# A retention and mixture-of-experts layer with the orders of all engines and all PSUM banks laid out anew

### Which function is being tuned?

```python
def layer(x):
    h = layernorm(x)
    q, k = rotary(h @ Wq.T), rotary(h @ Wk.T)          # 4 heads of 32
    v, g = h @ Wv.T, h @ Wg.T                          # 4 heads of 64
    scores = (q * 32**-0.5 @ k.T) * decay_mask         # causal, gamma_h ** (t - s)
    o = scores @ v
    o = o * rsqrt(mean(o * o, -1) + 1e-5) * g_norm_w * silu(g)
    x = x + o @ Wo.T
    h = layernorm(x)
    comb = top-2 of softmax(h @ gate_w.T), renormalized
    y = sum_e comb[e] * (silu(h @ up_w[e] + up_b[e]) @ down_w[e] + down_b[e])
    return x + y + silu(h @ sh_up_w + sh_up_b) @ sh_down_w + sh_down_b
```

### Which lines change?

Nothing that is computed changes. The lists of all five engines are in another order, and nearly every entry of `PLACE` names another bank. On the sync engine the third `widen` comes ahead of the first store. Some cores of the diff:

```diff
             widen(0)
             widen(1)
+            widen(2)
             store(0)
-            widen(2)
             store(1)
...
 # VectorE, end of its list
...
-            add_attention(3, 0)
-            stats2(3, 0)
-            state(3, 1)
-            add_attention(3, 1)
-            result(1)
             gating(2, 6)
...
+            x2_lo(3, 1)
             route_a(3)
             rank(3)
+            gating(2, 7)
+            gating(2, 8)
             route_b(3)
+            result(0)
+            result(1)
             mix(3, 0)
+            state(3, 1)
             mix(3, 1)
...
 # TensorE, retention
...
-            after(v_sb, 1, 0)
-            qk_t(1, 0)
-            after(sg, 1, 0)
-            state_add(1, 0)
             after(ogr, 0, 0)
             scores(0, 1)
...
+            scores(1, 0)
+            after(qkt, 1, 1)
+            state_add(1, 0)
+            after(qkt, 2, 0)
+            state_add(1, 1)
+            after(rparts, 2, 1)
+            state_add(2, 0)
+            after(sg, 2, 1)
+            proj_out(0, 0)
             attend(1, 0)
...
+            scores(2, 0)
+            after(sg, 3, 1)
             state_add(2, 1)
+            after(rparts, 3, 1)
+            state_add(3, 0)
...
 # TensorE, groups 1 and 2: up_proj spread between down_proj
...
-            y_t(0)
-            down_proj(1, 2)
             down_proj(1, 3)
             down_proj(1, 4)
+            after(ogr, 3, 1)
+            comb_t(2)
+            after(xl2, 3, 0)
+            up_proj(2, 2)
             down_proj(1, 5)
             down_proj(1, 6)
             down_proj(1, 7)
+            after(hid, 2, 2)
+            out_t(3, 1)
+            up_proj(2, 3)
             down_proj(1, 8)
-            after(hid, 2, 8)
+            after(hid, 2, 3)
+            proj_out(3, 1)
             down_proj(2, 0)
+            after(x1, 3, 1)
+            up_proj(2, 4)
+            up_proj(2, 5)
             down_proj(2, 1)
...
 # TensorE, end of its list
...
+            down_last(3, 0)
+            after(outs, 0)
+            state_add(3, 1)
+            after(outs, 1)
+            comb_t(3)
             up_proj(3, 2)
-            down_last(3, 0)
             down_last(3, 1)
...
```

More of the change, by code:

```diff
@@ L467, in _ @@
             low_experts()
+            rstd1(3)
+            square_eps(1, 0)
             rms(0, 0)
             normalize_out(0, 0)
-            square_eps(1, 0)
             low_x(4)
-            rstd1(3)
             rstd1(4)
@@ L477, in _ @@
             rstd2(0, 0)
+            square_eps(2, 0)
             rms(1, 0)
             normalize_out(1, 0)
-            square_eps(2, 0)
             rstd2(0, 1)
-            square_eps(2, 1)
             rms(1, 1)
             normalize_out(1, 1)
+            square_eps(2, 1)
             rstd2(1, 0)
+            square_eps(3, 0)
             rms(2, 0)
-            square_eps(3, 0)
             normalize_out(2, 0)
             rstd2(1, 1)
+            rms(2, 1)
+            square_eps(3, 1)
+            normalize_out(2, 1)
             rstd2(2, 0)
[L491 to L494, removed]
             rms(3, 0)
             normalize_out(3, 0)
+            rstd2(2, 1)
+            rstd2(3, 0)
             rms(3, 1)
             normalize_out(3, 1)
-            rstd2(3, 0)
             rstd2(3, 1)
@@ L617, in _ @@
             split_w(2)
+            x1_hi(1)
             split_w(1)
-            x1_hi(1)
+            x1_hi(2)
             gates(0, 0)
+            qk_sb(0, 0)
+            gates(0, 1)
             values(0, 0)
-            x1_hi(2)
-            gates(0, 1)
+            x1_hi(3)
             values(0, 1)
-            qk_sb(0, 0)
-            x1_hi(3)
             split_experts()
@@ L629, in _ @@
             values(1, 0)
+            values(1, 1)
             squares(0, 0)
+            split_biases()
             gates(1, 0)
             gates(1, 1)
+            values(2, 0)
             qk_sb(1, 0)
-            split_biases()
-            qk_sb(1, 1)
+            gates(2, 0)
             x1_hi(4)
-            values(1, 1)
             squares(0, 1)
             transposed_out(0, 0)
-            values(2, 0)
-            gates(2, 0)
             values(2, 1)
+            qk_sb(1, 1)
+            qk_sb(2, 0)
@@ L643, in _ @@
+            gates(2, 1)
             squares(1, 0)
             values(3, 0)
+            qk_sb(2, 1)
+            gates(3, 0)
             transposed_out(0, 1)
-            gates(2, 1)
             x2_hi(0, 0)
-            gates(3, 0)
-            qk_sb(2, 0)
             squares(1, 1)
             transposed_out(1, 0)
-            qk_sb(2, 1)
             gates(3, 1)
+            values(3, 1)
+            qk_sb(3, 0)
             x2_hi(0, 1)
-            transposed_out(1, 1)
+            squares(2, 0)
@@ L656, in _ @@
+            qk_sb(3, 1)
+            exps(0)
             hidden(0, 0)
-            squares(2, 0)
             hidden(0, 1)
             hidden(0, 2)
+            transposed_out(1, 1)
             hidden(0, 3)
-            qk_sb(3, 0)
-            qk_sb(3, 1)
+            hidden(0, 4)
             x2_hi(1, 0)
+            hidden(0, 5)
             transposed_out(2, 0)
[L665 to L668, removed]
+            comb_rows(0)
             hidden(0, 6)
+            comb_sb(0)
@@ L670, in _ @@
             hidden(0, 7)
             squares(2, 1)
-            comb_rows(0)
-            comb_sb(0)
+            x2_hi(1, 1)
             hidden(0, 8)
-            exps(1)
[L676 to L682, removed]
+            hidden(1, 0)
+            hidden(1, 1)
+            squares(3, 0)
+            transposed_out(2, 1)
+            hidden(1, 2)
@@ L683, in _ @@
+            x2_norm(2, 0)
+            exps(1)
             x2_hi(2, 0)
+            hidden(1, 3)
+            transposed_out(3, 0)
+            hidden(1, 4)
+            comb_rows(1)
             comb_sb(1)
-            comb_rows(1)
             x2_norm(2, 1)
+            hidden(1, 5)
+            hidden(1, 6)
             x2_hi(2, 1)
-            squares(3, 1)
-            transposed_out(3, 0)
-            hidden(1, 3)
+            hidden(1, 7)
+            hidden(1, 8)
+            x2_norm(3, 0)
@@ L691, in _ @@
             exps(2)
             sums(0)
-            hidden(1, 4)
-            hidden(1, 5)
-            transposed_out(3, 1)
[L696 to L703, removed]
+            hidden(2, 0)
+            squares(3, 1)
+            x2_hi(3, 0)
+            hidden(2, 1)
+            comb_rows(2)
+            comb_sb(2)
+            hidden(2, 2)
@@ L706, in _ @@
             hidden(2, 5)
+            x2_norm(3, 1)
+            x2_hi(3, 1)
             hidden(2, 6)
+            exps(3)
             hidden(2, 7)
@@ L710, in _ @@
             sums(1)
[L711 to L716, removed]
             hidden(3, 0)
             hidden(3, 1)
+            sums(2)
+            comb_sb(3)
             hidden(3, 2)
@@ L724, in _ @@
             hidden(3, 7)
-            comb_sb(3)
             hidden(3, 8)
@@ L958, in _ @@
             low_w(2)
+            rotary(0, 0)
+            stats1(0, 1)
+            rotate(0, 0)
             low_w(1)
-            stats1(0, 1)
-            rotary(0, 0)
+            rotary(0, 1)
             stats1(1, 0)
-            rotate(0, 0)
-            rotary(0, 1)
-            state(0, 0)
             rotate(0, 1)
@@ L969, in _ @@
             rotary(1, 0)
[L970 to L978, removed]
             stats1(2, 0)
@@ L981, in _ @@
             stats1(3, 0)
-            stats1(3, 1)
+            state(0, 0)
+            gate_out(0, 0)
+            mean_squares(0, 0)
+            rotate(1, 0)
+            state(0, 1)
+            stats1(3, 1)
+            masked(0, 1)
+            low_biases()
+            rotary(1, 1)
+            rotary(2, 0)
+            rotate(1, 1)
+            rotate(2, 0)
             gate_out(0, 1)
+            rotary(2, 1)
+            masked(1, 0)
             mean_squares(0, 1)
+            state(1, 0)
@@ L985, in _ @@
+            add_attention(0, 0)
             state(1, 1)
-            add_attention(0, 0)
-            masked(1, 0)
             stats2(0, 0)
-            rotary(2, 0)
-            rotary(2, 1)
+            state(2, 0)
+            rotate(2, 1)
+            gate_out(1, 0)
+            mean_squares(1, 0)
+            rotary(3, 0)
             normalize2(0, 0)
[L992 to L995, removed]
             masked(1, 1)
+            rotate(3, 0)
@@ L997, in _ @@
             add_attention(0, 1)
-            state(2, 0)
             x2_lo(0, 0)
             stats2(0, 1)
+            gate_out(1, 1)
+            rotary(3, 1)
+            normalize2(0, 1)
+            masked(2, 0)
+            x2_lo(0, 1)
+            rotate(3, 1)
             mean_squares(1, 1)
-            gate_out(1, 1)
-            normalize2(0, 1)
             state(2, 1)
             add_attention(1, 0)
+            state(3, 0)
             stats2(1, 0)
-            x2_lo(0, 1)
-            masked(2, 0)
@@ L1009, in _ @@
```

(408 more changed lines are left out.)

### What did one profiled run look like?

One profiled execution on the slowest core, in us unless ns is written; L12 is line 12 of the kernel. 1 busy time (PEld: TensorE's weight loads), 2 busy tenths in 40 slices (PEclk: granted clock), 3 DMA queues, 4 the chain that ended last, 5 costly groups with the idle time before them and its releaser, 6 DMA issues.

```text
span 134.4 us, 3547 instructions
## 1 busy us (share of the span) xinstructions
PE 127.1 (95%) x1341; PEld 100.3 (75%) x1341; DVE 103.0 (77%) x314; ACT 68.9 (51%) x136; POOL 50.1 (37%) x78
## 2 busy tenths in 40 slices
PE   5999979999999999999999999999996999999990
PEld 5898968899888888886885495778542844898980
DVE  2499999999958998999998949930524993698961
ACT  3469675773745374656475235897141015627230
POOL 6676967896828348006501625200000051000000
PEclk9999999999999999999999999999999999999997
DMA  4999970000000000000690185000159420000005
GB/s 105 318 371 376 329 277 7 0 7 0 7 0 5 0 0 5 0 5 7 247 375 6 72 334 228 0 0 0 48 135 339 185 78 7 0 0 2 0 5 156
DMA packets 9893, 13.58 MB, mean 101 GB/s; under 512 B 1378, under 2 KB 7036, under 8 KB 9876
## 3 DMA queue, kind: packets, MB, share of 16 engines
q1 hardware_dynamic: 9172, 12.82, 27.4%
q10 hardware_dynamic: 704, 0.52, 1.2%
HBM read 12.25 MB, written 1.10 MB: 99 GB/s over the span
## 4 chain that ended last, share of the span: by engine, by line
PE 80%; DVE 9%; DMA 4%; issue 2%; SPq 1%; POOL 0%; DVEq 0%; ACT 0%; POOLq 0%
PE bM L1287 6%; PE bU L1109 6%; PE bA L1194 6%; PE bU L1287 5%; PE bU L1111 5%; PE bU L1110 5%; PE bU L1213 3%; PE bA L1162 3%; DMA CB<-scratch 3%; PE bU L1154 2%; PE bA L1101 2%; PE bA L1188 2%; DVE RB L761 2%; PE bA L1263 2%; DVE QKR L767 2%
## 5 line engine op out<-in xcount | busy, mean ns | idle before, releaser
L907 DVE TENSOR_TENSOR HG<-CB,HB 128x512 f32<-128x512 f32 x24 | 15.9, 686 | 5.4 <-DMA CB<-scratch 4.2
L423 POOL TENSOR_TENSOR RR<-SS,NHALF 128x8 f32<-128x8 f32 x8 | 13.7, 1719 | 13.2 <-DVE SS L795 13.2
L437 POOL TENSOR_SCALAR VE<-MV 128x2 f32<-128x2 f32 x8 | 2.1, 266 | 40.8 <-DVE MV L820 40.8
L568 ACT ACTIVATE HB<-bU,UB 128x512 f32<-128x512 f32 x19 | 12.8, 687 | 7.8 <-PE bU L1111 4.0
L775 DVE TENSOR_TENSOR SC<-bA,MASK 128x512 f32<-128x512 f32 x16 | 10.3, 682 | 0.2
L1109 PE MATMUL bU<-WH,XH 128*128 128x256 f32 x30 | 9.8, 325 | 0.2 <-POOL XL L418 0.2
L1194 PE MATMUL bA<-V,SC 128*64 128x64 f32 x256 | 9.2, 225 | 0.0
L553 ACT ACTIVATE XN<-X,NM,RS 128x128 f32<-128x128 f32 x8 | 3.5, 485 | 10.4 <-DVE NM L834 10.4
L1287 PE MATMUL bU<-HG,DW 128*128 128x512 f32 x16 | 7.5, 599 | 1.3 <-DVE HG L907 1.3
L1194 PEld LDWEIGHTS bA<-V,SC 128*64 128x64 f32 x256 | 8.1, 138 | 0.6
L430 POOL TENSOR_TENSOR OG<-OGR,RR 128x512 f32<-128x512 f32 x8 | 8.3, 1042 | 0.5
(11 more groups left out here) (248 smaller groups left out, 357.6 us busy)
## 6 DMA issues: line engine op xcount, KB each, us to landing
CB<-scratch SPq DMA_DIRECT2D x12, 512.0 KB, 5.5
ROT<-rotary_tables SPq DMA_DIRECT2D x8, 256.0 KB, 4.6
X<-x SPq DMA_DIRECT2D x8, 128.0 KB, 4.7
out<-OUT SPq DMA_DIRECT2D x7, 128.0 KB, 1.9
CB<-xt SPq DMA_DIRECT2D x3, 256.0 KB, 4.8
UW<-upw SPq DMA_DIRECT2D x1, 576.0 KB, 4.7
DW<-dnw SPq DMA_DIRECT2D x1, 576.0 KB, 4.6
W<-wqkvg ACTq DMA_DIRECT2D x3, 128.0 KB, 3.3
```

Source lines behind the costliest of these rows:

```text
L423: pool.tensor_tensor(RR[:, n], SS[:, n], NHALF[:, 0:2 * H], ALU.pow).then_inc(rr.sem, 1)
L568: act.activation(HB[:, k, :], place("up_proj", g, k), ACT.Silu, bias=UB[:, e:e + 1]).then_inc(hid.sem, 1)
L907: dve.tensor_tensor(HG[:, k % RING, :], CB[:, k - 1, :], HB[:, k, :], ALU.mult).then_inc(gated.sem, 1)
```

### How long did it take before?

| | before |
|---|---|
| profiled execution's own time | 136.16 us |
| its span | 134.4 us |
| TensorE (PE) busy | 127.1 us (95%), granted clock 0.995 |
| VectorE (DVE) busy | 103.0 us (77%) |
| ScalarE (ACT) busy | 68.9 us (51%) |
| GpSimd (POOL) busy | 50.1 us (37%) |
| PE's share of the chain that ended last | 80% |
| last PE step ends, last VectorE step ends | 130.4 us, 131.5 us |

### What was predicted before the run?

TensorE was taken to bound the kernel, busy 127.1 of 134.4 us. 136.3 - 1.3 - 1.2 + 0.8 + 0.6 + 0.3 = 135.5 us with all waits; expecting about half of them gave 134.7 us, range 133.0 to 136.8.

### Did it help?

Change in run time: -2.9%.

The change makes the kernel faster: 132.59 us (132.46 to 133.23) against 136.51 us (136.29 to 137.48), medians of four runs each, a ratio of 0.9709 (95% interval 0.9651 to 0.9767). The span falls from 134.4 to 130.8 us.

The account below looks back on a forecast made before the run.

Parts of the forecast that it names:

- TensorE bounds the kernel: Whole kernel: TensorE is busy for 127.1 of 134.4 us, and its steps themselves stay.
- 4.0 us were put behind TensorE's last step: End of the kernel: of the 7.3 us without TensorE, 4.0 lie behind its last step.
- the 1.3 us wait for the gating: Gating of group 2: TensorE's wait, due to a broadcast issued after group 0's store, goes away, 1.3 us less.
- leaving the small tiles costs 0.20 us, and six fewer runs of them 1.2 us: TensorE's small-tile steps: 23 runs before, 17 after, each 0.20 us to leave, so 1.2 us less.
- the charge of 0.8 us for a wait near the end: After the last router: TensorE waits for both results on VectorE, behind two gatings and the routing, about 0.8 us more.
- the charge of 0.6 us for the third broadcast of the router's weights: Third `comb_t`: only some 6.5 us of TensorE work before `down_proj` needs its 4.32 us broadcast, perhaps 0.6 us more.
- The 0.3 us charged for the retention's new order: Retention: its new order, with VectorE nearly full there, may add 0.3 us.
- Half of 1.7 us of new waits: New waits of 0.8, 0.6 and 0.3 us: about half of them were expected to come.

### Why was the prediction wrong: two gains too small or missing, and waits that did not come?

The measured gain of 3.9 us has three causes that runs isolate. Moving the third widening ahead of the stores, alone in the kernel before, gave 1.36 us (136.40 to 135.04). Taking a long GpSimd step away from under a VectorE addition gave a further 0.70 us (to 134.34). And standing small-tile steps (`scores`, `state_add` and `attend`, which contract 32 rows or write 32 or 64 output partitions at a time) side by side on TensorE is worth about 1.6 us: full-size products put between the seven such neighbours of the changed kernel cost 1.83 us more than the same products at the ends of those runs, and one of the seven neighbourhoods, worth 0.20, was there before. Together that is 1.36 + 0.70 + 1.63 = 3.7 us. The three were measured in different kernels, the last by taking it back. No run takes the rest apart, 0.2 us and what makes up for the new wait of 0.3 us. Nor does any run try the new PSUM banks alone; but none of TensorE's three waits before was put down to the reader of a bank (1.3 us for the gated hidden layer, 0.7 for the rotated parts, 0.2 for the low halves of an input).

Point by point:

- That TensorE bounds the kernel was right: busy for 95% of the span before and 96% after. But the idle time was read wrongly: 4.0 us were put behind TensorE's last step, which ends at 130.85 us of 134.4 and so leaves 3.6. Between its first step and its last TensorE was idle for 2.1 us, in waits of 1.25, 0.72 and 0.15 us, and only the first of them was taken up.
- That the 1.3 us wait for the gating goes with the order of the sync engine was right, and it went whole. The move is also what lets the new order put the first result on VectorE behind the gating of group 2: with the store still ahead, that gating would wait for a broadcast that waits for a store of a result that comes after it.
- That leaving the small tiles costs 0.20 us, and six fewer runs of them 1.2 us, was right in its mechanism and too small. Entering counts too: a `state_add` takes 0.36 us behind any other step and 0.22 behind another `state_add`. The prediction looked at the full-size step behind `attend` only, and three neighbouring pairs of `state_add` in the new lists bring 0.14 us each on top. The Trainium skill's page "TensorEngine Tiling (Array Packing)", under "Key Properties", says that changing the tiling mode drains TensorE; the trace agrees, at 0.14 to 0.20 us a change.
- The first step that failed is the charge of 0.8 us for a wait near the end, behind two gatings, the routing and two results on VectorE. It was 0. From the end of the last router at 105.97 us TensorE had 7.46 us of steps before it asked, among them `down_proj` at 0.86 us each, and VectorE was through 0.6 us before that, 6.84 us behind the router. A wait of 0.8 us would have needed only 6.0 us of steps on TensorE, for which the prediction gave no count.
- The second is the charge of 0.6 us for the third broadcast of the router's weights, said to have only 6.5 us of TensorE work ahead of the product that needs it. The work there took 9.1 us, and no wait appeared, if only just: the gating that reads the broadcast was done 0.26 us before the product started.
- The 0.3 us charged for the retention's new order came, as one wait of 0.3 us; no row stood behind that size, so its agreement is luck.
- What the prediction left out without a reason, and the largest single term it missed, is the VectorE addition of the rotary parts. It took 1.85 us in place of 0.68, since it read two SBUF operands while GpSimd ran a 2.67 us split of the expert weights, and TensorE waited 0.72 us for it. The change puts one-operand statistics and PSUM reads under the split instead. The wait stood among TensorE's waits before (0.7 us), yet was counted as no part of the change. With the split moved away from under the addition, the addition took 0.68 us and the kernel 0.70 us less. The Trainium skill's page "SBUF — State Buffer", under "Who interferes with whom", says that a VectorE instruction with two SBUF inputs contends with a GpSimd instruction that reads SBUF, and one with at most one, outside its two-port modes, does not; the trace agrees, as VectorE's PSUM readers under the same split kept their 0.68 us.

Half of 1.7 us of new waits was charged, and 0.3 us came on balance (0.3 and 0.2 us are new, and an old one of 0.2 went); 0.7 us of an old wait and about 0.4 us of tile changes were left out. That is 0.55 + 0.7 + 0.4, or about 1.65 of the 2.1 us between the forecast 134.7 and the measured 132.6; no run takes the remaining 0.45 apart.

### What carries over to other kernels?

Where one engine is busy for 95% of the span, count the changes of its state as well as its steps: each change of tile size cost 0.14 to 0.20 us here, and grouping was worth 1.6 us. But grouping by itself can hand its gain to the next wait: three swaps of neighbours in the old lists gained nothing that the times show (134.28 against 134.34 us), since behind two of them a transpose came 0.3 us later and the copy that follows it held up TensorE. Before charging a wait to a new order, add up the waiting engine's own steps in that stretch with their lengths from the trace, and ask of each wait that is already there which overlap made it.

### What did the runs show of the hardware?

- A `state_add` of 16 products took 0.36 us behind `scores`, `attend` or a full-size step, and 0.22 behind another `state_add`. A full-size product step behind a small-tile step took 0.20 us more, and a group of four transposes 0.15 (0.59 against 0.44).
- A 128x128 product of float32 operands with a fresh weight is recorded twice and took 0.22 us where a float32 transpose of that size took 0.11.
- One VectorE addition of two SBUF operands lasted until 0.5 us behind the end of GpSimd's 2.67 us step (1.85 us in place of 0.68); the same addition without that step beside it took 0.68. In the changed kernel two such additions overlap a GpSimd step as well, at 12.04 and 37.11 us; they took 0.99 and 1.34 us, and each ended 0.55 us behind the end of that step.
